# One core, four graph layers: the neighbour stage's subtraction and two steps of the cosine stage move to GpSimd

## The chip, the core and the metric

The kernel runs on one core of a Trainium2 chip. The core's engines are TensorE (PE in the rows), VectorE (DVE), ScalarE (ACT), GpSimd (POOL) and SyncE (SP, which here only starts transfers). Each works through its own list of instructions in order, and they meet at semaphores. The metric is the time of one execution in microseconds of device time.

## What is computed

Four layers over a graph of N = 3327 nodes with 128 features, each followed by a residual sum and a layer norm: an attention layer with 128 heads, a cosine attention, two convolution hops, and a layer that adds to the adjacency matrix the four nearest neighbours of every node. The second and the fourth hold what is changed:

```python
# layer 1: attention with the cosine of the rows
norm2 = jnp.linalg.norm(x, axis=1, keepdims=True)
cos = beta[0] * (x @ x.T) / (norm2 @ norm2.T + 1e-07)
masked = cos + (1.0 - adj) * -1000000000.0
P = jax.nn.softmax(masked, axis=1)
return P @ x
# layer 3: the 4 nearest rows of z, kept as weights and added to the graph
sq = jnp.sum(z * z, axis=-1)
d2 = jnp.maximum(sq[:, None] + sq[None, :] - 2.0 * (z @ z.T), 0.0)
S = jnp.exp(-jnp.sqrt(d2 + 1e-10) / (2.0 * sigma))
ranks = jnp.argsort(jnp.argsort(-S, axis=-1), axis=-1)
S = jnp.where(ranks < k, S, 0.0)
A2 = S + A
out = _lap_mul(A2, x) @ W2 + b2
```

## The kernel before

The program is a row of stages with a barrier after each. The attention stage takes most of the time; the change touches two later ones, `cosine_attention` and `nearest_neighbours`. Both go through the 3327 rows in RT = 26 tiles of 128 rows (the last has 127). A tile is 128 partitions by 3327 columns of fp32; its products come from TensorE in NP = 7 pieces of 512 columns (the last 255) into a ring of PSUM buffers. Every engine has a loop over the tiles written out by hand (`tiles`: two tiles, then a hardware loop over pairs, then the last two), with `t` the tile and `p = t % 2` its buffer. A body of an engine's loop need not hold work of one tile only, and its order is the order of the engine.

**Cosine stage.** DVE's body of tile t (L1583) does, in this order: `multiply_norms(t+1)` (the product of the norms of the next tile, L1536), `correct(t)` (the mask from 0/1 to -1e9/0 in place, L1543; then two operations of a Newton step that sharpens ACT's reciprocal, L1547 and L1550), `finish(t-2)` (the output row of an earlier tile), `scores(t)` (seven pieces from PSUM times beta and the reciprocal, L1562; then mask added and the row maximum taken, L1568). ACT's body of tile t: `probs(t-1)` (softmax's exponential, L1611), `invert(t+1)` (reciprocal as Ln and Exp, L1603 and L1605, a table load ahead of each), `empty(t-1)` (turned scores out of PSUM, L1620). PE's body: `dot(t)`, then `aggregate(t-1)`, which turns the scores and multiplies them with x. GpSimd only copies the tile's columns of x, `own_t` (L1476), for PE. SP loads the tile's rows of the adjacency into `mask[p]` when L1568 of tile t-2 is done.

**Neighbour stage.** DVE's body of tile t is `distances(t)` (seven pieces from PSUM and `squares`, L1951; a clamp, L1955), then `keep(t-1)`: the eight largest (L1962), the last four of them overwritten (L1966), the kept four replaced by zero in a copy `others` (L1969), `near - others` (L1971), which leaves only the kept ones, and their sum with the tile's adjacency and the row sum (L1976). ACT does the square root, the exponential and the next tile's `squares` in between. PE multiplies `own_t` with all columns, seven pieces into six PSUM buffers; its first piece of tile t waits for `own_ready`, which GpSimd's copy of tile t's columns (L1892) raises. SP stores the tile's sum and, once the store has landed, loads the adjacency of tile t+2 into the same buffer.

Line numbers here are those of this kernel; the changed one has its own.

Of the kernel before, what the change touches and what calls it, by code (L numbers as in the profile page):

```python
# [13 lines left out]
N, D = 3327, 128  # L14
# [35 lines left out]
def node_rows(t):  # L50

    return bass.ds(t * 128, width(t))
# [1370 lines left out]
def cosine_attention(nc, sem, adj, beta, gram, x_rows, y_rows):  # L1423
    pieces, groups = banks(N), tile_groups()
    NP, NG = len(pieces), len(groups)
    with ExitStack() as ctx:
# [26 lines left out]
        DS = 4  # L1453
# [71 lines left out]
        def _(dve):  # L1525
# [13 lines left out]
            def correct(t, p):  # L1539
                n, base = width(t), t * DS  # L1540

                dve.wait_ge(loaded[p], count(t, p))
                dve.tensor_scalar(mask[0:n, p, :], mask[0:n, p, :], 1.0, 1.0e9, ALU.subtract, ALU.mult) \  # L1543
                    .then_inc(masked, 1)

                dve.wait_ge(inverse_ready, t * 2 + 2)
                dve.tensor_tensor(product[0:n, p, :], product[0:n, p, :], near_inverse[0:n, p, :], ALU.mult) \  # L1547
                    .then_inc(steps, 1)
                dve.wait_ge(steps, base + 1)
                dve.scalar_tensor_tensor(out=product[0:n, p, :], in0=product[0:n, p, :], scalar=-2.0,  # L1550
                                         in1=near_inverse[0:n, p, :], op0=ALU.add, op1=ALU.mult) \
                    .then_inc(steps, 1)

            def scores(t, p):

                n, base = width(t), t * DS
                dve.wait_ge(steps, base + 2)
# [13 lines left out]
                dve.wait_ge(steps, base + 3)  # L1571
# [270 lines left out]
def nearest_neighbours(nc, sem, adj, gram, graph, row_sums):  # L1842
# [3 lines left out]
    with ExitStack() as ctx:  # L1846
# [5 lines left out]
        near = sb("s_near", [128, 2, N + TOP - KEEP])  # L1852
        others = sb("s_others", [128, N + TOP - KEEP])
# [11 lines left out]
        passed_dve, passed_pool = sem("s_passed_dve"), sem("s_passed_pool")  # L1865
        block = ctx.enter_context(nc.Block())

# [17 lines left out]
        @block.gpsimd  # L1885
        def _(pool):
            def body(t, p):
                n = width(t)
                if after(t, 2):
                    pool.wait_ge(dotted, t * NP - NP)  # L1890
                    pool.sem_inc(passed_pool, 1)
                pool.tensor_copy(own_t[:, p, 0:n], gram.xt[:, node_rows(t)]).then_inc(own_ready, 1)  # L1892

            tiles(pool, body)
# [18 lines left out]
        def _(act):  # L1913
# [8 lines left out]
            def body(t, p):  # L1922
                n = width(t)
                act.wait_ge(clamped, t + 1)
                act.activation(near[0:n, p, 0:N], near[0:n, p, 0:N], ACT.Sqrt).then_inc(rooted, 1)
                act.wait_ge(rooted, t + 1)
                act.activation(near[0:n, p, 0:N], near[0:n, p, 0:N], ACT.Exp, scale=-0.5) \
# [5 lines left out]
            tiles(act, body)  # L1933

        @block.vector
        def _(dve):
            for p in range(2):
                dve.memset(near[:, p, N:], -1.0).then_inc(ends_made, 1)
            dve.wait_ge(ends_made, 2)
# [4 lines left out]
            def distances(t, p):  # L1944
                n = width(t)
                dve.wait_ge(squares_ready, t + 1)
                if not isinstance(t, int) or t < RT - 1:
                    take_square(t + 1, 1 - p)
                for b, (a, w) in enumerate(pieces):
                    dve.wait_ge(dotted, t * NP + (b + 1))  # L1950
                    dve.scalar_tensor_tensor(out=near[0:n, p, a:a + w], in0=dots[0:n, b % 6, 0:w], scalar=-2.0,  # L1951
# [3 lines left out]
                dve.tensor_scalar(near[0:n, p, 0:N], near[0:n, p, 0:N], 0.0, 1e-10, ALU.max, ALU.add) \  # L1955
                    .then_inc(clamped, 1)

            def keep(t, p):
                n, base = width(t), t * 5
                dve.wait_ge(near_ready, t + 1)  # L1960
                dve.sem_inc(passed_dve, 1)
                dve.max(top[0:n, p, :], near[0:n, p, 0:N]).then_inc(stepped, 1)  # L1962
# [13 lines left out]
                dve.tensor_tensor_reduce(out=adj_in[0:n, p, :], in0=near[0:n, p, 0:N], in1=adj_in[0:n, p, :],  # L1976
# [3 lines left out]
                dve.tensor_copy(column_of(row_sums, t), own_sum[0:n, p]).then_inc(stepped, 1)  # L1980

            def body(t, p):
# [6 lines left out]
            tiles(dve, body, end=RT + 1)  # L1989
# [104 lines left out]
```

## Time and profile before

| | |
|---|---|
| median of 3 runs | 22525.88 us (22517.17 to 22533.28) |
| the profiled execution: its own time | 22537.06 us |
| its span, first to last instruction | 22535.4 us |
| busy share of the span | PE 87%, ACT 84%, DVE 74%, POOL 65% |
| cosine stage, from the trace | about 665 us of the span |
| neighbour stage, from the trace | about 630 us of the span |

The profile is that of one execution. Its page gives the busy time of each engine over the whole span, which mixes stages with different limits; the views by stretch of time and the timeline give what an engine did within a stage. A row of the timeline says when an instruction started, how long it took, which line it is and, in brackets, how long its engine had been idle and who ended that.

### The profile page before, as it was taken

To read this page: it belongs to the slowest core of one execution; us is meant where nothing else is said; L and a number is where in the kernel's file an instruction comes from. 1 tells how busy PE (TensorE), PEld (TensorE's weight loads), DVE (VectorE), ACT (ScalarE), POOL (GpSimd) and SP (SyncE) were. 2 spreads that over 40 slices of the span, in tenths; PEclk is the share of its full clock that TensorE was granted. 3 is DMA by queue.
4 is the path that set the end of the run, shared out by engine and by line. 5 is a ranking of instruction groups with operands and counts; after the bars stand their busy time and mean duration, and the time that the engine had idled before them with its cause. 6 is when DMAs were issued, how large, how long until landed. Compare 5 with 4: busy or idle time off the path is not lost. (4 is left out here: it accounts for less than half of the span.)

```text
span 22535.4 us, 707661 instructions
## 1 busy us (share of the span) xinstructions
PE 19611.4 (87%) x195280; PEld 9429.7 (42%) x195280; DVE 16696.7 (74%) x32974; ACT 18875.7 (84%) x34148; POOL 14542.6 (65%) x14546
## 2 busy tenths in 40 slices
PE   4499999999999999999999999999997777766844
PEld 1344443444434444344444444344443444446714
DVE  1488887888878888788888888788885666674182
ACT  1499999999999999999999999999996777553342
POOL 1288887888878888788877888788885555400000
PEclk6799999999999999999999999999998777788967
DMA  6611112111121111211122111211111111312433
GB/s 174 217 61 61 61 61 83 61 61 62 61 82 62 61 61 61 83 61 61 61 77 67 61 61 62 83 61 62 61 61 58 64 64 64 102 67 100 149 130 112
DMA packets 902473, 1761.41 MB, mean 78 GB/s; under 512 B 182713, under 2 KB 642176, under 8 KB 868960
## 3 DMA queue, kind: packets, MB, share of 16 engines
q1 hardware_dynamic: 898487, 1714.23, 23.9%
q0 software_dynamic: 3744, 44.28, 0.6%
q8 instruction: 112, 1.84, 0.0%
q14 instruction: 130, 1.06, 0.0%
HBM read 1545.38 MB, written 212.41 MB: 78 GB/s over the span
## 5 line engine op out<-in xcount | busy, mean ns | idle before, releaser
L940 POOL TENSOR_TENSOR a_probs_t<-a_probs_t,a_adj_f 128x512 f32<-128x512 f32 (+2 forms) x9216 | 12435.1, 1376 | 2740.9 <-ACT a_probs_t L1129 2695.3
L1077 DVE CUSTOM_DVE_ANT_1 a_unused<-a_score,a_adj 128x832 bf16<-128x832 f32 x12288 | 12024.5, 1020 | 2629.0 <-PE a_score L970 2608.4
L1137 ACT ACTIVATE a_probs_t<-a_probs_t 128x512 f32<-128x512 f32 (+2 forms) x9984 | 7542.9, 798 | 0.4 <-POOL a_probs_t L940 0.3
L992 PE MATMUL a_turn<-a_q,a_k 64*128 64x512 f32 (+1 forms) x19968 | 6338.2, 463 | 252.9 <-DMA a_q<-q_planes 82.9
L970 PE MATMUL a_score<-a_k_max,a_q_max 64*128 64x416 f32 x24576 | 5796.8, 399 | 251.6 <-DMA a_q_max<-q_planes 146.1
L1129 ACT ACTIVATE a_probs_t<-a_turn 128x512 f32<-128x512 f32 (+2 forms) x9216 | 5855.4, 690 | 42.0 <-PE a_turn L992 22.4
L1021 PE MATMUL a_acc<-a_probs_t,a_v 128*9 128x256 f32 x79872 | 5631.9, 381 | 2.5 <-ACT a_probs_t L1137 1.6
L1122 ACT ACTIVATE a_probs_t<-a_turn 128x512 f32<-128x512 f32 (+1 forms) x6912 | 4759.8, 703 | 229.7 <-PE a_turn L1003 202.5
L992 PEld LDWEIGHTS a_turn<-a_q,a_k 64*128 64x128 f32 (+1 forms) x19968 | 2807.5, 184 | 3450.1 <-issue 1092.3
L970 PEld LDWEIGHTS a_score<-a_k_max,a_q_max 64*128 64x128 f32 x24576 | 2472.1, 185 | 1692.5 <-issue 847.7
L1003 PE MATMUL a_turn<-a_adj_t,a_thrice_b 128*32 128x512 bf16 x30720 | 2796.9, 389 | 42.2 <-DMA a_adj_t<-a_adj_split 42.2
L1021 PEld LDWEIGHTS a_acc<-a_probs_t,a_v 128*9 128x9 f32 x79872 | 1686.9, 89 | 2376.7 <-ACT a_probs_t L1137 1349.2
L940 POOL TENSOR_TENSOR b_probs_t<-b_probs_t,b_adj_f 128x256 f32<-128x256 f32 (+1 forms) x1536 | 1221.7, 822 | 701.8 <-ACT b_probs_t L1129 686.7
L1096 DVE TENSOR_TENSOR a_probs_t<-a_turn,a_adj_f 128x512 f32<-128x512 f32 x2304 | 1512.5, 684 | 36.2 <-PE a_turn L992 33.0
L1003 PEld LDWEIGHTS a_turn<-a_adj_t,a_thrice_b 128*32 128x32 bf16 x30720 | 657.2, 93 | 1805.7 <-issue 1748.8
L992 PE MATMUL b_turn<-b_q,b_k 64*128 64x256 f32 (+1 forms) x3328 | 916.5, 452 | 550.0 <-DMA b_q<-q_planes 516.7
L1077 DVE CUSTOM_DVE_ANT_1 b_unused<-b_score,b_adj 128x832 bf16<-128x832 f32 x1024 | 1023.4, 1018 | 126.2 <-PE b_score L970 124.5
L1129 ACT ACTIVATE b_probs_t<-b_turn 128x256 f32<-128x256 f32 (+1 forms) x1536 | 600.3, 418 | 605.3 <-PE b_acc L1021 552.3
L1096 DVE TENSOR_TENSOR b_probs_t<-b_turn,b_adj_f 128x256 f32<-128x256 f32 (+1 forms) x1280 | 517.4, 421 | 742.6 <-PE b_turn L992 740.9
L1143 ACT ACTIVATE a_q<-a_turn 32x512 fp32r<-32x512 f32 x1536 | 903.3, 588 | 159.5 <-PE a_turn L1033 122.0
L1077 DVE DVE_READ_ACCUMULATOR2_ANT a_unit_max<- 128x1 f32 x12288 | 1017.5, 83 | 0.0
L1137 ACT ACTIVATE b_probs_t<-b_probs_t 128x512 f32<-128x512 f32 (+2 forms) x1920 | 972.9, 541 | 3.1
(277 smaller groups left out, 12316.8 us busy)
## 6 DMA issues: line engine op xcount, KB each, us to landing
a_k_max<-k_planes SPq DMA_DIRECT2D x1536, 208.0 KB
a_k<-k_planes SPq DMA_DIRECT2D x1536, 208.0 KB
a_v<-v_tiles SPq DMA_DIRECT2D x768, 117.0 KB
hop_rows_in<-in_adj_dram SPq DMA_DIRECT2D x50, 1663.5 KB
b_k_max<-k_planes SPq DMA_DIRECT2D x256, 208.0 KB
b_k<-k_planes SPq DMA_DIRECT2D x256, 208.0 KB
a_q_max<-q_planes SPq DMA_DIRECT2D x1536, 32.0 KB
a_q_max<-q_planes SPq DMA_DIRECT2D x3072, 16.0 KB
```

What stands on the lines that cost most here:

```text
L940: pool.tensor_tensor(ring_of(tiles), ring_of(tiles), adj_of(tiles), ALU.add).then_inc(added_pool, 1)
L970: mm = pe.matmul(score[k % 2][0:ROWS, side, 0:PIECE], q_max[p][rows, j * ROWS:j * ROWS + ROWS], k_max[p][rows, u * PIECE:u * PIECE + PIECE ...
L992: mm = pe.matmul(turn[0:n, SLOTS.index(("Q", w)) % TURNS, 0:CROWS], k_op[p][rows, i * 128:i * 128 + n], q_op[p][rows, :], start=True, stop ...
L1003: mm = pe.matmul(turn[at:at + n, slot, 0:CROWS].rearrange("m (j n) -> m j n", n=ROWS), thrice_b[:, 0:n], adj_t[:, :, plan.place_in_psum(w) ...
L1021: mm = pe.matmul(acc[at:at + VC, :], v_op[p][0:n, tile_of(w), :], probs_t[0:n, w % RING, half * HALF_ROWS:(half + 1) * HALF_ROWS], start=( ...
L1077: dve.tensor_tensor_reduce(out=unused[0:ROWS, k % 2], in0=score[k % 2][0:ROWS, :, 0:PIECE], in1=adj_rows[0:ROWS, j].rearrange("q (s n) -> ...
L1096: dve.tensor_tensor(ring_of(tiles), turn_of(tiles), adj_of(tiles), ALU.add).then_inc(freed["D"], 1)
L1122: act.activation(ring_of(tiles), turn_of(tiles), ACT.Exp, scale=2.0).then_inc(freed["A"], 1)
L1129: act.activation(ring_of(tiles), turn_of(tiles), ACT.Copy).then_inc(freed["B"], 1)
L1137: act.activation(ring_of(tiles), ring_of(tiles), ACT.Exp, scale=2.0).then_inc(raised, 1)
L1143: act.activation(q_op[p][a:b, :], turn[a:b, SLOTS.index(("S", 0)) % TURNS, 0:CROWS], ACT.Copy) \
```

## The change

In the **neighbour stage** the subtraction goes from DVE to GpSimd (`leave_kept`), whose body now is the copy of tile t's columns and then the subtraction of tile t-1. DVE's sum (`add_kept`) of tile t-2 stands between `distances(t)` and `find_kept(t-1)`. `near` has three buffers instead of two, `others` two instead of one, and the loops of DVE, ACT and GpSimd are written out over six tiles (`tiles_by_three`). The loops of PE and SP are as they were. In the **cosine stage** the mask and the first operation of the Newton step go to GpSimd (`refine`), behind its copy of the same tile's columns; DVE waits for them (`refined`) ahead of the second operation. The adjacency's load waits for the same step of DVE as before. Indices of `near` that only change from `p` to `r = t % 3` are left out below.

```diff
-        DS = 4
+        refined = sem("c_refined")
+        DS = 3
...
                 pool.tensor_copy(own_t[:, p, 0:width(t)], gram.xt[:, node_rows(t)]).then_inc(own_ready, 1)
+                refine(t, p)
+
+            def refine(t, p):
+
+                n = width(t)
+                pool.wait_ge(loaded[p], count(t, p))
+                pool.sem_inc(passed_pool, 1)
+                pool.tensor_scalar(mask[0:n, p, :], mask[0:n, p, :], 1.0, 1.0e9, ALU.subtract, ALU.mult) \
+                    .then_inc(masked, 1)
+                pool.wait_ge(inverse_ready, t * 2 + 2)
+                pool.sem_inc(passed_pool, 1)
+                pool.tensor_tensor(product[0:n, p, :], product[0:n, p, :], near_inverse[0:n, p, :], ALU.mult) \
+                    .then_inc(refined, 1)
...
             def correct(t, p):
-                n, base = width(t), t * DS
-
-                dve.wait_ge(loaded[p], count(t, p))
-                dve.tensor_scalar(mask[0:n, p, :], mask[0:n, p, :], 1.0, 1.0e9, ALU.subtract, ALU.mult) \
-                    .then_inc(masked, 1)
-
-                dve.wait_ge(inverse_ready, t * 2 + 2)
-                dve.tensor_tensor(product[0:n, p, :], product[0:n, p, :], near_inverse[0:n, p, :], ALU.mult) \
-                    .then_inc(steps, 1)
-                dve.wait_ge(steps, base + 1)
+                n = width(t)
+
+                dve.wait_ge(refined, t + 1)
                 dve.scalar_tensor_tensor(out=product[0:n, p, :], in0=product[0:n, p, :], scalar=-2.0,
...
-        near = sb("s_near", [128, 2, N + TOP - KEEP])
-        others = sb("s_others", [128, N + TOP - KEEP])
+        near = sb("s_near", [128, 3, N + TOP - KEEP])
+        others = sb("s_others", [128, 2, N + TOP - KEEP])
...
+        def tiles_by_three(eng, body, end=RT):
+
+            sixes = (RT - 4) // 6
+            for t in range(2):
+                body(t, t % 2, t % 3)
+            with eng.Fori(0, sixes) as six:
+                for j in range(2, 8):
+                    body(six * 6 + j, j % 2, j % 3)
+            for t in range(6 * sixes + 2, end):
+                body(t, t % 2, t % 3)
...
+            def leave_kept(t, p, r):
+
+                n = width(t)
+                pool.wait_ge(stepped, t * 3 + 3)
+                pool.sem_inc(passed_pool, 1)
+                pool.tensor_tensor(others[0:n, p, 0:N], near[0:n, r, 0:N], others[0:n, p, 0:N], ALU.subtract) \
+                    .then_inc(kept, 1)
+
+            def body(t, p, r):
+                if not isinstance(t, int) or t < RT:
+                    n = width(t)
+                    if after(t, 2):
+                        pool.wait_ge(dotted, t * NP - NP)
+                        pool.sem_inc(passed_pool, 1)
+                    pool.tensor_copy(own_t[:, p, 0:n], gram.xt[:, node_rows(t)]).then_inc(own_ready, 1)
+                if after(t, 1):
+                    leave_kept(t - 1, 1 - p, (r + 2) % 3)
...
+                if after(t, 3):
+                    dve.wait_ge(kept, t - 2)
+                    dve.sem_inc(passed_dve, 1)
...
-                dve.match_replace(others[0:n, :], top[0:n, p, :], near[0:n, p, :], 0.0).then_inc(stepped, 1)
-                dve.wait_ge(stepped, base + 3)
-                dve.tensor_tensor(near[0:n, p, 0:N], near[0:n, p, 0:N], others[0:n, 0:N], ALU.subtract) \
-                    .then_inc(stepped, 1)
+                dve.match_replace(others[0:n, p, :], top[0:n, p, :], near[0:n, r, :], 0.0).then_inc(stepped, 1)
+
+            def add_kept(t, p):
+                n = width(t)
                 dve.wait_ge(loaded[p], count(t, p))
-                dve.wait_ge(stepped, base + 4)
+                dve.wait_ge(kept, t + 1)
...
                 if not isinstance(t, int) or t < RT:
-                    distances(t, p)
-                if after(t, 1):
-                    keep(t - 1, 1 - p)
+                    distances(t, p, r)
+                if after(t, 2):
+                    add_kept(t - 2, p)
+                if after(t, 1) and (not isinstance(t, int) or t <= RT):
+                    find_kept(t - 1, 1 - p, (r + 2) % 3)
```

On GpSimd, the neighbour stage before: the copies of the tiles' columns, a wait ahead of each, and nothing else (the rows named ISA, REGISTER_ALU and BRANCH are waits, semaphore steps and loop control).

```order
L1892 COPY s_own_t<-z_xt 128x128 x2
L38 UNCONDITIONAL_BRANCH
L38 ISA
L1892 ISA
L1892 COPY s_own_t<-z_xt 128x128
L1890 ISA
L1892 ISA
L1892 COPY s_own_t<-z_xt 128x128
```

On GpSimd, the same place in the changed kernel, from inside its loop over six tiles.

```order
L1919 COPY s_own_t<-z_xt 128x128
L1908 ISA
L1910 TENSOR_TENSOR s_others<-s_near,s_others 128x3327
L1917 ISA
L1919 ISA
L1919 COPY s_own_t<-z_xt 128x128
```

Between two copies there now stands a subtraction over 3327 columns, with its wait for DVE (L1908) ahead of it.

On DVE, the neighbour stage before, the body of tile 1 (`distances(1)`, then `keep(0)`).

```order
L1951 SCALAR_TENSOR_TENSOR s_near<-s_dots,s_squares 128x512 x6
L1951 SCALAR_TENSOR_TENSOR s_near<-s_dots,s_squares 128x255
L1955 TENSOR_SCALAR s_near<-s_near 128x3327
L1962 MAX s_top<-s_near 128x8
L1966 MEMSET s_top 128x4
L1969 MATCH_REPLACE s_others<-s_top,s_near 128x3331
L1971 TENSOR_TENSOR s_near<-s_near,s_others 128x3327
L1976 ISA s_adj_in,s_own_sum<-s_near,s_adj_in 128x3327
```

On DVE, the changed kernel, from the last piece of `distances(t)` in its loop to the end of the body.

```order
L1983 SCALAR_TENSOR_TENSOR s_near<-s_dots,s_squares 128x255
L1987 TENSOR_SCALAR s_near<-s_near 128x3327
L2005 ISA
L2006 REGISTER_ALU
L2008 ISA s_adj_in,s_own_sum<-s_others,s_adj_in 128x3327
L2008 ISA s_own_sum 128x1
L2012 ISA
L2012 COPY row_sums<-s_own_sum 128x1
L1994 MAX s_top<-s_near 128x8
L1995 ISA
L1998 MEMSET s_top 128x4
L2001 MATCH_REPLACE s_others<-s_top,s_near 128x3331
```

The subtraction is gone, the sum (L2008) has moved ahead of the search, and the replacement (L2001) is now the last instruction of the body; behind it come the pieces of the next tile.

## Rows read from the trace of the kernel before

**Rows 1.** Stretches: us, busy PE, PEld, DVE, ACT, POOL (count), granted clock, DMA share, GB/s.

```profile
19825.00:20490.00 665.00, 450.92 (x2394) 318.36 (x2394) 519.99 (x444) 402.88 (x338) 8.14 (x29) 0.83 0.19 67
21500.00:22130.00 630.00, 228.11 (x364) 91.68 (x364) 539.55 (x445) 297.24 (x129) 7.57 (x26) 0.64 0.36 138
```

**Rows 2.** Timeline, one tile of the neighbour stage, DVE: start, duration, line, operation.

```profile
21761.25 4.01 DVE L1951 SCALAR_TENSOR_TENSOR s_near<-s_dots,s_squares 128x512 f32<-128x512 f32 x7
21765.29 1.89 DVE L1955 TENSOR_SCALAR s_near<-s_near 128x3327 f32<-128x3327 f32 x1
...
21774.83 3.62 DVE L1971 TENSOR_TENSOR s_near<-s_near,s_others 128x3327 f32<-128x3327 f32 x1
21778.64 3.63 DVE L1976 CUSTOM_DVE_ANT_0 s_adj_in<-s_near,s_adj_in 128x3327 f32<-128x3327 f32 x1 [0.19 <-DVE s_near L1971]
```

**Rows 3.** Timeline, first tile of the neighbour stage: GpSimd's copy, PE's products, DVE's clamp.

```profile
21501.30 0.52 POOL L1892 COPY s_own_t<-z_xt 128x128 f32<-128x128 f32 x2 [17.82 <-POOLq L2013]
...
21501.65 8.41 PE L1907 MATMUL s_dots<-z_xt,s_own_t 128*128 128x512 f32 x14 [7.45 <-POOL s_own_t L1892]
...
21510.72 1.89 DVE L1955 TENSOR_SCALAR s_near<-s_near 128x3327 f32<-128x3327 f32 x1
```

**Rows 4.** Groups by line and shape, GpSimd: count, busy us, mean ns, idle before.

```profile
L940 POOL TENSOR_TENSOR a_probs_t<-a_probs_t,a_adj_f 128x512 f32<-128x512 f32 x7680 | 9691.4, 1285 | 2104.8 <-ACT a_probs_t L1129 2060.2 <-DMA a_adj_f<-a_adj_turned 3.2
L940 POOL TENSOR_TENSOR a_probs_t<-a_probs_t,a_adj_f 128x1024 f32<-128x1024 f32 x768 | 1832.2, 2386 | 1.0 <-DMA a_adj_f<-a_adj_turned 0.6 <-issue 0.3
...
L546 POOL TENSOR_TENSOR ta_rest<-ta_whole,ta_part 128x1280 f32<-128x1280 f32 x24 | 62.3, 2595 | 188.2 <-ACT ta_part L610 180.4 <-PE ta_turn_f L588 7.8
```

**Rows 5.** Timeline, end of the neighbour stage: the last store ahead, the last load, DVE.

```profile
22042.00 0.35 SPq L1872 DMA_DIRECT2D graph<-s_adj_in  x1
...
22047.40 0.26 SPq L1878 DMA_DIRECT2D s_adj_in<-in_adj_dram  x1
...
22055.69 3.62 DVE L1971 TENSOR_TENSOR s_near<-s_near,s_others 128x3327 f32<-128x3327 f32 x1
...
22113.48 3.62 DVE L1976 CUSTOM_DVE_ANT_0 s_adj_in<-s_near,s_adj_in 127x3327 f32<-127x3327 f32 x1 [38.84 <-DMA s_adj_in<-in_adj_dram]
```

**Rows 6.** Timeline, cosine stage, DVE: one tile, then the same line 13 tiles later.

```profile
20085.93 1.95 DVE L1536 TENSOR_SCALAR c_product<-x_square_along,c_own_norm 128x3327 f32<-128x3327 f32 x1
20087.80 1.89 DVE L1543 TENSOR_SCALAR c_mask<-c_mask 128x3327 f32<-128x3327 f32 x1
...
20093.26 3.63 DVE L1550 SCALAR_TENSOR_TENSOR c_product<-c_product,c_near_inverse 128x3327 f32<-128x3327 f32 x1
...
20097.50 2.07 DVE L1562 SCALAR_TENSOR_TENSOR c_score<-c_dots,c_beta_all,c_product 128x512 f32<-128x512 f32 x3
...
20105.19 3.63 DVE L1568 CUSTOM_DVE_ANT_0 c_score<-c_score,c_mask 128x3327 f32<-128x3327 f32 x1 [0.22 <-DVE c_score L1562]
...
20385.71 1.96 DVE L1536 TENSOR_SCALAR c_product<-x_square_along,c_own_norm 127x3327 f32<-127x3327 f32 x1
```

**Rows 7.** Timeline, the same tile, ACT: scores emptied, softmax, reciprocal's last step.

```profile
20081.46 1.11 ACT L1620 ACTIVATE c_score_t<-c_turn 128x512 f32<-128x512 f32 x2 [3.63 <-PE c_turn L1504]
...
20089.13 3.06 ACT L1611 ACTIVATE c_score<-c_score,c_neg_peak 128x3327 f32<-128x3327 f32 x1
...
20097.88 2.98 ACT L1605 ACTIVATE c_near_inverse<-c_near_inverse 128x3327 f32<-128x3327 f32 x1
```

**Rows 8.** Stretch of the same tile, columns of rows 1: the adjacency load's end.

```profile
20092.00:20093.00 1.00, 0.73 (x2) 0.00 (x0) 1.00 (x1) 0.98 (x3) 0.00 (x0) 1.00 0.06 27
```

**Rows 9.** Timeline, first stage: GpSimd's cast alone, then DVE and GpSimd at one time.

```profile
70.06 1.04 POOL L215 CAST p_part<-p_full 128x1024 fp32r<-128x1024 f32 x1 [5.20 <-ACT p_full L201]
...
80.63 1.23 DVE L216 TENSOR_TENSOR p_part<-p_full,p_part 128x1024 f32<-128x1024 f32 x1
...
81.26 1.48 POOL L215 CAST p_part<-p_full 128x1024 fp32r<-128x1024 f32 x1 [7.64 <-ACT p_full L201]
```

**Rows 10.** Groups by line and shape, DVE, attention stage.

```profile
L1096 DVE TENSOR_TENSOR a_probs_t<-a_turn,a_adj_f 128x512 f32<-128x512 f32 x2304 | 1512.5, 684 | 36.2 <-PE a_turn L992 33.0 <-DMA a_adj_f<-a_adj_turned 3.0
```

More of the change, by code:

```diff
@@ L1886, in _ @@
         def _(pool):
-            def body(t, p):
+            def leave_kept(t, p, r):
                 n = width(t)
[L1889 to L1894, printed above, removed]
+                pool.wait_ge(stepped, t * 3 + 3)
[11 more added lines that the diff above has]
+                    leave_kept(t - 1, 1 - p, (r + 2) % 3)
+            tiles_by_three(pool, body, end=RT + 1)
         @block.tensor
@@ L1920, in add_squares, with body @@
                                bias=own_square[0:n, p]).then_inc(squares_ready, 1)
-            def body(t, p):
+            def body(t, p, r):
                 n = width(t)
                 act.wait_ge(clamped, t + 1)
-                act.activation(near[0:n, p, 0:N], near[0:n, p, 0:N], ACT.Sqrt).then_inc(rooted, 1)
+                act.activation(near[0:n, r, 0:N], near[0:n, r, 0:N], ACT.Sqrt).then_inc(rooted, 1)
                 act.wait_ge(rooted, t + 1)
-                act.activation(near[0:n, p, 0:N], near[0:n, p, 0:N], ACT.Exp, scale=-0.5) \
+                act.activation(near[0:n, r, 0:N], near[0:n, r, 0:N], ACT.Exp, scale=-0.5) \
                     .then_inc(near_ready, 1)
@@ L1932, in _, with distances @@
             add_squares(0, 0)
-            tiles(act, body)
+            tiles_by_three(act, body)
         @block.vector
         def _(dve):
-            for p in range(2):
-                dve.memset(near[:, p, N:], -1.0).then_inc(ends_made, 1)
-            dve.wait_ge(ends_made, 2)
+            for r in range(3):
+                dve.memset(near[:, r, N:], -1.0).then_inc(ends_made, 1)
+            dve.wait_ge(ends_made, 3)
             def take_square(t, p):
                 dve.tensor_copy(own_square[0:width(t), p], column_of(gram.square, t)).then_inc(square_ready, 1)
-            def distances(t, p):
+            def distances(t, p, r):
                 n = width(t)
                 dve.wait_ge(squares_ready, t + 1)
+                if after(t, 3):
+                    dve.wait_ge(kept, t - 2)
+                    dve.sem_inc(passed_dve, 1)
                 if not isinstance(t, int) or t < RT - 1:
@@ L1950, in distances @@
                     dve.wait_ge(dotted, t * NP + (b + 1))
-                    dve.scalar_tensor_tensor(out=near[0:n, p, a:a + w], in0=dots[0:n, b % 6, 0:w], scalar=-2.0,
+                    dve.scalar_tensor_tensor(out=near[0:n, r, a:a + w], in0=dots[0:n, b % 6, 0:w], scalar=-2.0,
                                              in1=squares[0:n, p, a:a + w], op0=ALU.mult, op1=ALU.add) \
@@ L1954, in distances, with find_kept @@
                 dve.wait_ge(subtracted, t * NP + NP)
[L1955 removed]
+                dve.tensor_scalar(near[0:n, r, 0:N], near[0:n, r, 0:N], 0.0, 1e-10, ALU.max, ALU.add) \
                     .then_inc(clamped, 1)
[L1958 to L1959 removed]
+            def find_kept(t, p, r):
+                n, base = width(t), t * 3
                 dve.wait_ge(near_ready, t + 1)
                 dve.sem_inc(passed_dve, 1)
[L1962 removed]
+                dve.max(top[0:n, p, :], near[0:n, r, 0:N]).then_inc(stepped, 1)
                 dve.wait_ge(stepped, base + 1)
@@ L1979, in keep, with body @@
                 dve.wait_ge(graph_ready, t + 1)
-                dve.tensor_copy(column_of(row_sums, t), own_sum[0:n, p]).then_inc(stepped, 1)
-            def body(t, p):
+                dve.tensor_copy(column_of(row_sums, t), own_sum[0:n, p]).then_inc(summed, 1)
+            def body(t, p, r):
                 if not isinstance(t, int) or t < RT:
-                    distances(t, p)
-                if after(t, 1):
-                    keep(t - 1, 1 - p)
+                    distances(t, p, r)
[3 more added lines that the diff above has]
+                    find_kept(t - 1, 1 - p, (r + 2) % 3)
             take_square(0, 0)
-            tiles(dve, body, end=RT + 1)
+            tiles_by_three(dve, body, end=RT + 2)
 def store_output(nc, sem, x_rows, out):
```

8 lines of the change are left out of this document (4 added, 4 removed).

## Prediction

> **What bounds the kernel now.** The page gives a span of 22535.4 us, which mostly belongs to the attention stage, and nothing there changes. So I read the two changed stages apart. In the view by stretches [rows 1] DVE is busy 540 of 630 us in the neighbour stage and 520 of 665 us in the cosine stage, while GpSimd has 8 us of work in each. DVE is the bound of both, and the idea of handing it less is sound as far as shares go. What it costs is decided by order, so the timeline comes next.
>
> Neighbour stage [rows 2]: DVE runs without a gap. The seven pieces start at 21761.25, the clamp at 21765.29, the subtraction at 21774.83 and the sum at 21778.64. From here to tile 24's subtraction at 22055.69 [rows 5] are 13 tiles, so one takes 21.6 us. The pieces take only 4.0 us because TensorE had filled the PSUM ring long before. At the stage's start the ring is empty [rows 3]: from the copy of the columns (21501.30) to the first product (21501.65) pass 0.35 us, and from there to the clamp (21510.72) 9.07 us, because now the pieces come at TensorE's pace.
>
> Cosine stage [rows 6]: from one tile's norms to those 13 tiles later pass 299.8 us, 23.06 us each. Here DVE waits a little for TensorE within the pieces (20097.50 to 20105.19), and ACT has 3.63 us of idle time per tile [rows 7].
>
> **Neighbour stage, what moves.** DVE loses the subtraction, which with the wait behind it takes 21774.83 to 21778.64, 3.81 us a tile [rows 2]. GpSimd gains it, and there it stands between two copies of columns. That is where the new wait comes from: the copy for tile t+1 is queued behind the subtraction of tile t-1, this one waits for the replacement at the end of DVE's body of tile t, and DVE's next body begins with pieces that TensorE can't make without that copy. So the search of one tile, the subtraction, the copy, the products and the next distances run one behind the other, and nothing hides the subtraction. The three buffers of distances and the sum a tile later loosen other links, not this one.
>
> GpSimd's time for 128x3327 with two fp32 inputs is not in the trace. Its multiply takes 1.285 us for 512 columns and 2.386 for 1024 [rows 4], 2.15 ns a column, which gives 7.3 us for 3327; the subtraction of 1280 columns takes 2.595, at that rate 6.7 us. I take 7.2, by the two shapes of one line, and keep 6.7 to 7.4.
>
> The new period, each term from a row: GpSimd wakes, 0.2 (as DVE's 0.19 behind its own subtraction) [rows 2]; the subtraction, 7.2; the copy and the first product, 0.4 with its semaphore step, and products and distances from an empty ring, 9.1 [rows 3]; from the clamp to the end of the replacement 9.5 (21765.29 to 21774.83), and the sum that now stands between them, 3.63 with its two short followers, 3.9 [rows 2]. That is 30.3 us in place of 21.6: 8.7 more, over 24 bodies (tiles 2 to 25), 209 us.
>
> The end: the last load of 127 rows is issued at 22047.40 and the sum starts at 22113.48 [rows 5], 66.1 us after the issue and 38.84 us of them bare waiting. So the stage's end goes with that issue. It was 8.3 us ahead of tile 24's subtraction (22055.69). Now the sum of tile 23 comes in DVE's body of tile 25, ahead of a search of 7.7 us (the 9.5 less the clamp), and its store takes 5.4 (22042.00 to 22047.40): 2.3 us ahead of the same place. Another 6 us. **Neighbour stage: +215 us**, with bounds +203 (6.7 for the subtraction) to +220 (7.4).
>
> **Cosine stage, what moves.** DVE loses 5.46 us a tile (20087.80 to 20093.26) [rows 6], leaving 17.6. GpSimd gains a mask and a multiply of 7.2. For the mask the nearest row is its one-input cast, 1.04 us for 1024 columns [rows 9], at that rate 3.4 us; the upper bound is the two-input price, 7.3. Neither is on DVE's list, but DVE waits for the multiply ahead of L1550, and the multiply waits for ACT's reciprocal.
>
> Whether these 11 us run beside DVE is the open price. The rows show one half of it [rows 9]: GpSimd's cast takes 1.04 us alone; begun at 81.26, while DVE's two-input subtraction runs from 80.63 to 81.86, it takes 1.48 and ends at 82.74, 0.88 after DVE's end. It did its 1024 columns only when DVE was through. DVE's operations with one input in PSUM are free of this: 684 ns for 512 columns [rows 10] beside a busy GpSimd, much the pace of the pieces of rows 2. The other half, DVE held while GpSimd runs, no row shows. By symmetry I take it as full.
>
> Then one tile goes like this, from the start of DVE's body. The adjacency load, started by the sum before, is over after 6.3 us (20085.8 to 20092.1) [rows 6, 8]. The mask runs from 6.4 to 9.8, beside pieces from PSUM. ACT begins its softmax with the body now, since it no longer has emptying left to do then, and has the next reciprocal 11.7 us later (20089.13 to 20100.86) [rows 7]. The multiply runs from 11.7 to 18.9. DVE has done norms, Newton step and pieces by 14.0, but its sum with the mask (L1568) has two inputs in SBUF and starts at 18.9; with its followers it takes 4.1. The period is 23.0 in place of 23.06: what DVE gave away comes back as a held instruction. At the start the first tiles cost about 6 more (two multiplies at 7.2 for 3.6, nothing ahead to hide them), and behind the last load the mask and the multiply take 10.6 in place of 5.46, 5 more. **Cosine stage: +11 us.** A mask of up to 5.2 us would still be hidden; at 7.3 the multiply ends 2.1 later, +50 over 24 tiles.
>
> The Trainium skill, "SBUF — State Buffer", section "SBUF: two separate sides", says that VectorE and GpSimd share a port pair by an exclusive lock for the whole instruction, against VectorE's operations with two SBUF inputs or in a two-port mode; that is the full hold taken above, and if it holds in one direction only, the first rival below is the outcome.
>
> **Sum.** The profiled execution's 22537.06 + 215 + 11 = 22763; against the median of 22525.88, which the forecast is for, **22752 us**, 1.0% slower. The terms that could err alone (the subtraction's rate, 0.3 us of semaphores a tile) keep this case within 22730 to 22775.
>
> **The rivals.**
>
> *DVE isn't held by GpSimd.* Then the multiply hides, and ACT is the next bound: its 23.06 less 3.63 idle is 19.4 us [rows 7], 3.6 less a tile, over 23 tiles 83 us; with the first tile (+4) and the end (+5) -74. Total 22525.88 + 215 - 74 = 22667. For it: every DVE row beside a busy GpSimd that I have is undisturbed [rows 10], but all of those read PSUM. Against: rows 9. Chance 0.20.
>
> *The mask costs like a two-input operation*, with the hold: +50, 22802. Against: the cast of rows 9 is twice as fast a column. Chance 0.06.
>
> *The neighbour stage keeps its PSUM ring full*, the case that ends faster. Its place is the copy of the next tile's columns on GpSimd. If that copy ran ahead of the subtraction, TensorE would have its pieces ready as in rows 2, and DVE's body would be 21.6 - 3.8 = 17.8 us: -91 us over 24 tiles without the hold, and with it some -20, since the subtraction would hold the clamp. With the cosine stage at -74 to +11 the total is 22360 to 22520. The point from which it decides is that TensorE starts before the subtraction ends; a fast subtraction doesn't do it, as even at zero the chain is 30.3 - 7.2 = 23.1 us, longer than 21.6. Against it stands the order of GpSimd's instructions. Chance 0.03.
>
> *TensorE stays at the lower clock in the neighbour stage.* Its granted clock there is 0.64 on average [rows 1] and it will be idle longer. Of its two levels, 1.2 and 2.4 GHz, the lower would then serve all seven pieces; I estimate the 8.41 us of products in rows 3 at some 11 by that, 2.5 us a tile, +60 us: 22812. Against: rows 3 began after 7.45 idle us and took 9.07 with the clock rising on the way. Chance 0.05.
>
> **How the numbers follow.** The forecast has 0.66, the rivals 0.20, 0.06, 0.03 and 0.05. The range from 22650 to 22800 takes in the forecast and the first rival with its spread, and leaves out the others. A measurement of this kernel tells some 0.2%, 45 us, from no change. Slower by more: 0.96; within it: 0.02; faster: 0.02.
>
> **What would show it.** In the changed kernel's neighbour stage: a GpSimd subtraction near 7.2 us right behind each replacement, DVE idle some 10 us ahead of the first pieces with the release by TensorE, a tile in 30 us. In the cosine stage: GpSimd's multiply near 7.2 us in the middle of the pieces, and L1568 starting when it ends, or taking longer than 3.63 us; if DVE's rows stay at 3.6 beside it and a tile takes 19.5 us, the first rival is right. The prediction is wrong altogether if the first piece of a tile starts right behind the replacement.

## The result, and the profile after

The changed kernel takes 22838.11 us (median of 4 runs, 22828.63 to 22844.29) beside 22529.58 us for the kernel before (22517.17 to 22537.53) on the same chip: a ratio of 1.0137, with the interval 1.0122 to 1.0152. It is slower, as forecast, but by 309 us and not by 226, and so it lies 38 us above the predicted range.

Between the same marks in both traces (the identity that the cosine stage builds first, the first copy of columns in the neighbour stage, the root behind that stage) the cosine part grew by 108.7 us and the neighbour part from 683.3 to 877.2 us, by 193.9. The forecast was 11 and 215. So one stage came out 21 us too dear, and the other almost 100 us too cheap.

The view by stretches of the changed kernel, in the columns of [rows 1]: first a stretch of the cosine stage, then one of the neighbour stage.

```profile
19829.00:20603.00 774.00, 447.38 (x2394) 316.81 (x2394) 598.76 (x392) 402.88 (x339) 671.86 (x81) 0.78 0.16 57
21613.00:22437.00 824.00, 212.06 (x364) 89.58 (x364) 455.19 (x420) 297.23 (x129) 179.61 (x52) 0.61 0.27 106
```

In the neighbour stage DVE now has only 455 us of work in 824, and GpSimd 180: no engine is near full, which is what a chain looks like. In the cosine stage GpSimd is the fullest engine, with 672 us of 774. Worse, DVE has *more* busy time there than before (599 us against 520 in [rows 1]) although it has 52 instructions fewer: its instructions got longer.

**Neighbour stage.** One tile in the timeline of the changed kernel (start, duration, engine, line and operation; in brackets the idle time before it and what ended it), DVE from the end of one replacement to the next:

```profile
21851.83 3.61 DVE L2001 MATCH_REPLACE8 s_others<-s_top,s_near 128x3331 f32<-128x3331 f32 x1
...
21865.29 0.69 DVE L1983 SCALAR_TENSOR_TENSOR s_near<-s_dots,s_squares 128x512 f32<-128x512 f32 x1 [9.78 <-PE s_dots L1936]
21866.99 0.69 DVE L1983 SCALAR_TENSOR_TENSOR s_near<-s_dots,s_squares 128x512 f32<-128x512 f32 x1 [1.01 <-PE s_dots L1936]
...
21872.61 1.89 DVE L1987 TENSOR_SCALAR s_near<-s_near 128x3327 f32<-128x3327 f32 x1
21874.42 3.62 DVE L2008 CUSTOM_DVE_ANT_0 s_adj_in<-s_others,s_adj_in 128x3327 f32<-128x3327 f32 x1
...
21882.41 3.61 DVE L2001 MATCH_REPLACE8 s_others<-s_top,s_near 128x3331 f32<-128x3331 f32 x1
```

and GpSimd in the same place:

```profile
21855.63 7.19 POOL L1910 TENSOR_TENSOR s_others<-s_near,s_others 128x3327 f32<-128x3327 f32 x1 [23.20 <-DVE s_others L2001]
21862.76 0.29 POOL L1919 COPY s_own_t<-z_xt 128x128 f32 x1
21886.20 6.07 POOL L1910 TENSOR_TENSOR s_others<-s_near,s_others 128x3327 f32<-128x3327 f32 x1 [23.16 <-DVE s_others L2001]
21892.21 0.29 POOL L1919 COPY s_own_t<-z_xt 128x128 f32 x1
```

Read in order of time this is the chain of the prediction: the replacement ends at 21855.44, the subtraction starts 0.19 later, the copy of the next tile's columns follows it at 21862.76, the first distances come at 21865.29 after 9.78 idle us released by TensorE, and the clamp at 21872.61. In [rows 2] the seven pieces came without a gap. The stage's end is as in [rows 5], later: the last load is issued at 22354.37 and the sum starts at 22420.33, 66 us after it, 44 of them waiting.

```profile
22354.37 0.25 SPq L1896 DMA_DIRECT2D s_adj_in<-in_adj_dram  x1
```

```profile
22420.33 3.62 DVE L2008 CUSTOM_DVE_ANT_0 s_adj_in<-s_others,s_adj_in 127x3327 f32<-127x3327 f32 x1 [44.49 <-DMA s_adj_in<-in_adj_dram]
```

**Cosine stage.** GpSimd in the timeline of the changed kernel, one tile and the next:

```profile
20122.00 14.71 POOL L1485 TENSOR_SCALAR c_mask<-c_mask 128x3327 f32<-128x3327 f32 x1
20136.79 9.78 POOL L1489 TENSOR_TENSOR c_product<-c_product,c_near_inverse 128x3327 f32<-128x3327 f32 x1
20146.51 1.96 POOL L1477 COPY c_own_t<-x_xt 128x128 f32 x1
20148.55 14.71 POOL L1485 TENSOR_SCALAR c_mask<-c_mask 128x3327 f32<-128x3327 f32 x1
```

There is no idle time in these rows: from mask to mask 26.55 us pass, where a tile took 23.06 before [rows 6]. GpSimd is the bound, and its long pole is the mask. What it takes with nothing beside it shows at the last tile, where DVE has run dry:

```profile
20550.72 11.46 POOL L1485 TENSOR_SCALAR c_mask<-c_mask 127x3327 f32<-127x3327 f32 x1 [56.98 <-DMA c_mask<-in_adj_dram]
20562.26 7.19 POOL L1489 TENSOR_TENSOR c_product<-c_product,c_near_inverse 127x3327 f32<-127x3327 f32 x1
```

And DVE over the same tile:

```profile
20113.57 8.20 DVE L1550 TENSOR_SCALAR c_product<-x_square_along,c_own_norm 128x3327 f32<-128x3327 f32 x1
20121.69 3.70 DVE L1557 SCALAR_TENSOR_TENSOR c_product<-c_product,c_near_inverse 128x3327 f32<-128x3327 f32 x1
...
20126.03 2.07 DVE L1569 SCALAR_TENSOR_TENSOR c_score<-c_dots,c_beta_all,c_product 128x512 f32<-128x512 f32 x3
...
20133.49 6.00 DVE L1575 CUSTOM_DVE_ANT_0 c_score<-c_score,c_mask 128x3327 f32<-128x3327 f32 x1 [0.22 <-DVE c_score L1569]
...
20139.82 8.50 DVE L1550 TENSOR_SCALAR c_product<-x_square_along,c_own_norm 128x3327 f32<-128x3327 f32 x1
```

Lay the two over one another and each engine is seen to wait *inside* its instructions. The mask begins at 20122.00, DVE's second Newton operation (L1557) ends at 20125.39; 20125.39 and 11.46 are 20136.85, and the mask's recorded end is 20136.71. The multiply begins at 20136.79, DVE's sum (L1575) ends at 20139.49; plus 7.19 is 20146.68, recorded 20146.57. The norms (L1550), 1.95 us in the kernel before, begin at 20139.82 beside that multiply, end at 20148.32, 1.75 us after its end, and so take 8.50; a tile earlier they took 8.20. ACT, which waits for these norms, gets 3.49 us of idle time ahead of its logarithm, the first half of its reciprocal:

```profile
20121.80 2.98 ACT L1610 ACTIVATE c_near_inverse<-c_product 128x3327 f32<-128x3327 f32 x1 [3.49 <-DVE c_product L1550]
```

So the tile is 11.46 + 7.19 + 0.29 = 18.9 us of GpSimd's own work (the copy's 0.29 is its time in the neighbour stage) and some 7.5 in which DVE holds it.

### The profile page after: what moved, and what is told of

Same layout as the page of the kernel before. It is cut to its first block and busy times, and to the rows that moved or that the text cites. A ratio compares the mean times of both kernels' runs of the same rounds, so it can differ in the third digit from the quotient of the medians.

```text
span 22842.6 us, 707589 instructions
## 1 busy us (share of the span) xinstructions
PE 19598.0 (86%) x195280; PEld 9430.7 (41%) x195280; DVE 16692.6 (73%) x32897; ACT 18876.0 (83%) x34148; POOL 15381.5 (67%) x14624
```

## Experiments

Two theories stood at the start. *The hold*: DVE and GpSimd exclude each other for whole instructions, in both directions, and the neighbour stage's loss is a chain through GpSimd's queue. *The rival*: DVE isn't held, and what costs is only the order, or GpSimd's own time. Each run is compared with runs of the kernel before on the same chip (22546.14 us for `n_only`, `c_only`, `c_mult_only` and `n_copy_first`, 22539.32 us for `n_reordered`, `c_mask_only` and `c_mask_one`).

### n_only: the neighbour stage's change alone

The cosine stage goes back to the kernel before.

```diff
-                refine(t, p)
...
+                dve.wait_ge(loaded[p], count(t, p))
+                dve.tensor_scalar(mask[0:n, p, :], mask[0:n, p, :], 1.0, 1.0e9, ALU.subtract, ALU.mult) \
+                    .then_inc(masked, 1)
+
+                dve.wait_ge(inverse_ready, t * 2 + 2)
+                dve.tensor_tensor(product[0:n, p, :], product[0:n, p, :], near_inverse[0:n, p, :], ALU.mult) \
+                    .then_inc(steps, 1)
```

> The neighbour stage as changed, the cosine stage as before. The changed kernel's trace puts the neighbour stage at 877.2 us against 683.3 before, first copy to the next stage's square root. If the two parts don't touch each other: +194 us against the kernel before, a tile near 29.4 us, GpSimd's subtraction 6.1 to 7.2 us with DVE idle behind each replacement. If the two stages share a cost (longer code, a clock that carries over), it comes out elsewhere.

Measured: 22734.11 us, ratio 1.0085 (1.0068 to 1.0102), +188 us.

### c_only: the cosine stage's change alone

The neighbour stage goes back to the kernel before.

```diff
-                if after(t, 1):
-                    leave_kept(t - 1, 1 - p, (r + 2) % 3)
...
+                dve.wait_ge(stepped, base + 3)
+                dve.tensor_tensor(near[0:n, p, 0:N], near[0:n, p, 0:N], others[0:n, 0:N], ALU.subtract) \
+                    .then_inc(stepped, 1)
```

> The cosine stage as changed, the neighbour stage as before. By the changed kernel's trace +109 us: a tile of 26.5 us, GpSimd without a gap, its mask 11.5 us of own work, its multiply 7.2, and 7.5 us a tile in which it is held by DVE's two-input operations. If the parts touch each other, another sum than +109 and +194 together 303.

Measured: 22652.17 us, ratio 1.0046 (1.003 to 1.0063), +106 us. Together the parts give 294 of the 309 us; the missing 15 lie within the intervals of the two ratios, some 38 us each way. No action of one stage on the other shows beyond that, and the split read from the trace (194 and 109) agrees with the times.

### c_mult_only: only the multiply by GpSimd

The mask is DVE's again, where it stood in the kernel before. This is the change's cosine part without the operation that had been priced wrongly; the diff is against `c_only`.

```diff
-                pool.wait_ge(loaded[p], count(t, p))
-                pool.sem_inc(passed_pool, 1)
-                pool.tensor_scalar(mask[0:n, p, :], mask[0:n, p, :], 1.0, 1.0e9, ALU.subtract, ALU.mult) \
-                    .then_inc(masked, 1)
...
+                dve.wait_ge(loaded[p], count(t, p))
+                dve.tensor_scalar(mask[0:n, p, :], mask[0:n, p, :], 1.0, 1.0e9, ALU.subtract, ALU.mult) \
+                    .then_inc(masked, 1)
```

> Only the Newton step's first multiply on GpSimd, the mask back on DVE, the neighbour stage as before. Theory of the exclusive hold, as in the prediction's working with the mask off GpSimd: the multiply runs from the reciprocal (11.7 us into DVE's body) to 18.9, the sum with the mask can't start before, a tile of 23.0 us as before, total within +-15 us of the kernel before. Theory that only the mask's price hurt and the hold costs nothing: DVE's body is 19.4 us, ACT's 19.4, -75 us.

Measured: 22541.62 us, ratio 0.9999 (0.999 to 1.0009), no change. The interval is some 21 us each way, so a gain of 75 us would have shown. GpSimd's and DVE's rows of the timeline of this kernel:

```profile
20112.49 7.22 POOL L1485 TENSOR_TENSOR c_product<-c_product,c_near_inverse 128x3327 f32<-128x3327 f32 x1 [12.12 <-ACT c_near_inverse L1612]
20119.67 3.68 POOL L1477 COPY c_own_t<-x_xt 128x128 f32 x1
```

```profile
20115.12 1.23 DVE L1569 SCALAR_TENSOR_TENSOR c_score<-c_dots,c_beta_all,c_product 128x512 f32<-128x512 f32 x2 [0.96 <-PE c_dots L1503]
20116.58 6.63 DVE L1575 CUSTOM_DVE_ANT_0 c_score<-c_score,c_mask 128x3327 f32<-128x3327 f32 x1 [0.22 <-DVE c_score L1569]
```

DVE was relieved of 3.6 us a tile, and gained nothing: its sum, 3.63 us in [rows 6], starts at 20116.58 while the multiply runs and ends 3.50 us after the multiply's end (20119.71). The pieces, which read PSUM, come at their usual 0.6 to 0.75 us beside it. And the copy of 128 columns, 0.29 us by itself, takes 3.68, until that sum is through. The hold is there, in both directions, and the first rival is out: it wanted -75 us.

### n_copy_first: the next tile's columns copied ahead of the subtraction

The neighbour change alone, with GpSimd's body in another order; the diff is against `n_only`.

```diff
+            def copy_own(t, p):
+                n = width(t)
+                if after(t, 2):
+                    pool.wait_ge(dotted, t * NP - NP)
+                    pool.sem_inc(passed_pool, 1)
+                pool.tensor_copy(own_t[:, p, 0:n], gram.xt[:, node_rows(t)]).then_inc(own_ready, 1)
+
...
+                if not isinstance(t, int) or t < RT - 1:
+                    copy_own(t + 1, 1 - p)
                 if after(t, 1):
                     leave_kept(t - 1, 1 - p, (r + 2) % 3)
 
+            copy_own(0, 0)
```

> The neighbour stage as changed, but GpSimd copies the columns of tile t+1 ahead of the subtraction of tile t-1; the cosine stage as before. If the queue on GpSimd made the chain, TensorE's pieces are there when DVE wants them and the +194 us go. With the hold: the clamp, which runs at two elements a cycle, waits for the subtraction's end, takes some 4 to 5 us instead of 1.9, a tile of 20.3 us, -20 to -35 us against the kernel before. Without the hold: 17.8 us a tile, -91 us. If the chain has another cause: still near +194 us.

Measured: 22512.8 us, ratio 0.9985 (0.9976 to 0.9995), -33 us. One reordered copy turns +188 into -33, so the chain of the prediction, through the copy behind the subtraction, is the whole loss of the neighbour stage. The gain is a third of the -91 that DVE's lighter list is worth, and the timeline of this kernel says why, first on GpSimd, then on DVE:

```profile
21770.58 6.08 POOL L1903 TENSOR_TENSOR s_others<-s_near,s_others 128x3327 f32<-128x3327 f32 x1 [11.64 <-DVE s_others L1998]
21776.60 1.95 POOL L1911 COPY s_own_t<-z_xt 128x128 f32 x1
```

```profile
21770.38 4.00 DVE L1980 SCALAR_TENSOR_TENSOR s_near<-s_dots,s_squares 128x512 f32<-128x512 f32 x7
21774.41 3.99 DVE L1984 TENSOR_SCALAR s_near<-s_near 128x3327 f32<-128x3327 f32 x1
```

The pieces take 4.00 us beside the subtraction, as in [rows 2]. The clamp, 1.89 us in the changed kernel, takes 3.99 and ends 1.74 after the subtraction's end (21776.66); behind a subtraction of 7.21 us it took 5.12.

### n_reordered: the subtraction beside what it doesn't hold

If the hold falls on the clamp and spares the pieces, DVE should have the pieces and something else that is spared between the replacement and the clamp. DVE's body became: clamp of tile t, sum of t-2, replacement of t-1, pieces of t+1, search of t. Copies and squares go two tiles ahead. The cosine stage is that of the kernel before, and the diff is against `n_only`.

```diff
-                if not isinstance(t, int) or t < RT - 1:
-                    add_squares(t + 1, 1 - p)
+                if not isinstance(t, int) or t < RT - 2:
+                    add_squares(t + 2, p)
...
+                if not isinstance(t, int) or t < RT - 2:
+                    copy_own(t + 2, p)
...
-                    distances(t, p, r)
+                    clamp(t, r)
                 if after(t, 2):
                     add_kept(t - 2, p)
                 if after(t, 1) and (not isinstance(t, int) or t <= RT):
-                    find_kept(t - 1, 1 - p, (r + 2) % 3)
+                    replace_kept(t - 1, 1 - p, (r + 2) % 3)
+                if not isinstance(t, int) or t < RT - 1:
+                    distances(t + 1, 1 - p, (r + 1) % 3)
+                if not isinstance(t, int) or t < RT:
+                    find_kept(t, p, r)
```

> The neighbour stage rewritten so that the subtraction has work beside it that it doesn't hold: DVE's body of tile t is clamp of t, sum of t-2, replacement of t-1, then the pieces of t+1 from PSUM and the eight largest of t; GpSimd's copies run two tiles ahead; the cosine stage as before. By the theory of the hold, only DVE's operations with two SBUF inputs or at two elements a cycle are stopped, and pieces and search (4.1 + 3.8 us) are neither: the subtraction of 6.1 to 7.2 us fits beside them, the clamp stays at 1.9 us, a tile takes 21.5 - 3.8 = 17.7 us, -85 us against the kernel before. If GpSimd holds every DVE operation that reads SBUF, the search is held too and the tile stays near 21 us, -15 us.

Measured: 22438.67 us (22421.00 to 22443.21), ratio 0.9955 (0.9941 to 0.9968), -101 us, the fastest of all these kernels. In its timeline, GpSimd and then DVE:

```profile
21706.99 6.08 POOL L1903 TENSOR_TENSOR s_others<-s_near,s_others 128x3327 f32<-128x3327 f32 x1 [10.85 <-DVE s_others L2006]
21713.00 0.29 POOL L1911 COPY s_own_t<-z_xt 128x128 f32 x1
```

```profile
21699.15 3.62 DVE L2013 CUSTOM_DVE_ANT_0 s_adj_in<-s_others,s_adj_in 128x3327 f32<-128x3327 f32 x1
...
21706.78 4.00 DVE L1982 SCALAR_TENSOR_TENSOR s_near<-s_dots,s_squares 128x512 f32<-128x512 f32 x7
21710.70 3.61 DVE L1996 MAX8 s_top<-s_near 128x8 f32<-128x3327 f32 x1
...
21714.49 1.90 DVE L1989 TENSOR_SCALAR s_near<-s_near 128x3327 f32<-128x3327 f32 x1
21716.30 3.62 DVE L2013 CUSTOM_DVE_ANT_0 s_adj_in<-s_others,s_adj_in 128x3327 f32<-128x3327 f32 x1
```

Pieces and search run at 4.00 and 3.61 us beside the subtraction, as they did in the kernel before (4.01 and 3.62), and cover all of it, the clamp keeps its 1.90, and from sum to sum pass 17.15 us, against 21.6 before. Here the subtraction on GpSimd adds nothing to the rows of DVE. The search reads SBUF and isn't held, so the second case of the expectation (-15 us) is out; the first had 17.7 us a tile and -85 us, and why the tile is half a microsecond shorter still wasn't taken apart.

### c_mask_only: only the mask by GpSimd

The cosine stage's other half: the multiply stays with DVE. The neighbour stage is that of the kernel before, and so is what the diff stands against.

```diff
+                pool.wait_ge(loaded[p], count(t, p))
+                pool.sem_inc(passed_pool, 1)
+                pool.tensor_scalar(mask[0:n, p, :], mask[0:n, p, :], 1.0, 1.0e9, ALU.subtract, ALU.mult) \
+                    .then_inc(masked, 1)
...
-                dve.wait_ge(loaded[p], count(t, p))
-                dve.tensor_scalar(mask[0:n, p, :], mask[0:n, p, :], 1.0, 1.0e9, ALU.subtract, ALU.mult) \
-                    .then_inc(masked, 1)
```

> Only the mask on GpSimd, the multiply back on DVE, the neighbour stage as before. Theory of the exclusive hold: GpSimd's mask (11.5 us) and copy (0.3) and DVE's four operations of that kind (1.95 + 3.62 + 3.62 + 3.62 = 12.8) can't overlap, their sum is 24.6 us, a tile of 24.6 to 25.6 against 23.0, +40 to +65 us. Theory that the mask's length alone matters: it fits into DVE's 21.2 us body behind its load (6.3 + 11.5 = 17.8 us), -35 us.

Measured: 22557.53 us, ratio 1.0008 (0.9999 to 1.0017), +18 us, an interval that just takes in no change: neither the +40 to +65 of the hold, as I had summed it, nor the -35 without. GpSimd and DVE in this kernel's timeline:

```profile
20100.49 13.38 POOL L1485 TENSOR_SCALAR c_mask<-c_mask 128x3327 f32<-128x3327 f32 x1 [7.28 <-DMA c_mask<-in_adj_dram]
20113.92 2.86 POOL L1477 COPY c_own_t<-x_xt 128x128 f32 x1
```

```profile
20098.92 3.63 DVE L1556 SCALAR_TENSOR_TENSOR c_product<-c_product,c_near_inverse 128x3327 f32<-128x3327 f32 x1
...
20110.32 6.31 DVE L1574 CUSTOM_DVE_ANT_0 c_score<-c_score,c_mask 128x3327 f32<-128x3327 f32 x1 [0.22 <-DVE c_score L1568]
...
20122.79 3.62 DVE L1556 SCALAR_TENSOR_TENSOR c_product<-c_product,c_near_inverse 128x3327 f32<-128x3327 f32 x1
```

The hold is plain again: the mask waits for L1556 to end at 20102.55 and then takes its 11.3; L1574, begun at 20110.32, takes 6.31. But L1574 ends 2.76 us after the mask's recorded end (20113.87), less than the 3.6 that it needs alone. So DVE gets through some 0.8 us before the mask's record ends, and a sum of strict turns is too long by that: over 24 tiles some 20 us, which is about the distance from +18 to the near end of what was expected. This tile takes 23.87 us, and from tile 1 to tile 23 it is 23.72 on average, where 24.6 at least was expected and 23.06 is the time before.

### c_mask_one: the mask with one arithmetic step

The mask is adjacency times 1e9 in place of (adjacency - 1) times 1e9, so the subtraction of 1 is left out of what it computes; all else is as in `c_only`. It tells how GpSimd's price depends on the steps within one instruction.

```diff
-                pool.tensor_scalar(mask[0:n, p, :], mask[0:n, p, :], 1.0, 1.0e9, ALU.subtract, ALU.mult) \
+                pool.tensor_scalar(mask[0:n, p, :], mask[0:n, p, :], 1.0e9, None, ALU.mult) \
```

> The cosine stage as changed, but GpSimd's mask is one operation, adj times 1e9, with the subtraction of 1 left out, which shifts all of a row's masks alike; the neighbour stage as before. It asks what makes GpSimd's mask take 11.46 us, 3.4 ns a column, where its cast takes 1.0 and its two-input multiply 2.2. If the price goes by arithmetic steps: some 5 to 6 us, and a tile near 23.5 us, +10 to +25 us in all. If it goes by the form of the instruction: 11.4 us again, a tile of 26.5 us, +106 us.

Measured: 22586.48 us, ratio 1.0023 (1.0013 to 1.0033), +47 us, between the two expectations. The group of the mask in this kernel (times in ns, shortest, median and longest):

```profile
L1485 POOL TENSOR_SCALAR c_mask<-c_mask x26: 8636/12000/12007, 19836.5 to 20489.1; 128x3327 f32<-128x3327 f32 x25, 127x3327 f32<-127x3327 f32 x1
```

Free, the mask takes 8.64 us with one step (the shortest of the group, and the length in the last two tiles) and 11.46 with two. So the second step costs 2.82 us, and the two explanations share the price: without it there are still 8.64 us, more than the multiply of two inputs takes (7.19). GpSimd's list per tile is 12.00 + 10.15 + 1.95 = 24.1 us, still longer than the 23.06 of before, and still without a gap.

## Why the prediction was right and wrong

**The chain of the neighbour stage: right.** Each of its steps is in the rows after: the wake-up, the subtraction, the copy right behind it (0.29 us), products from an empty ring (from the copy to the clamp 9.85 us in the tile shown, where the sum had 9.5), the sum between clamp and search. `n_copy_first` shows that nothing else made the loss. The term that was mis-sized is above all the subtraction: 7.2 us was taken (the two shapes that it went by give 7.3), with 6.7 as the low end, and it is 7.19 in 13 and 6.08 in 12 of the 25 full tiles, 6.65 on average. The period is 29.47 us (24 steps from 21649.72 to 22356.99), not 30.3: 7.87 more than before and not 8.7, times 24 = 189 us. Over these 24 steps the subtraction gives back 0.57 us a tile, and copy, ring and pieces 0.27 (9.23 us on average from the subtraction's end to the clamp, 9.5 in the sum): some 14 and 6 us. With the last load, which moved by 6 us in the sum, this is the stage's +194; the bounds of 203 to 220 missed it by 9 us, because only the subtraction was given a range. Some 6 of these 9 us are ring and pieces, and 2 the subtraction.

**The hold between DVE and GpSimd: right, in both directions.** Half of it was in [rows 9], the other half was taken by symmetry, a guess that came true. `c_mult_only` and `n_copy_first` show both halves with nothing else in the way, and the first rival, with its chance of 0.20, is false. The Trainium skill, "SBUF — State Buffer", section "Who interferes with whom", says that a VectorE operation in a two-port mode and a GpSimd operation exclude each other, that the one issued first has the shared pair of ports for the whole instruction, that VectorE's operations with two SBUF inputs contend with a GpSimd operation that reads SBUF, and that those with at most one SBUF input outside the two-port modes are spared. The runs agree on what is held and what is spared: sum, norms and clamp are held (3.63 to 6.63 us in `c_mult_only`, 1.95 to 8.20 in the changed kernel, 1.89 to 3.99 in `n_copy_first`), the pieces and the search beside the subtraction are not (4.00 and 3.61 in `n_reordered`). By the record it isn't quite the whole instruction: behind the mask of the changed kernel the sum ends 2.78 us after the recorded end, and it takes 3.62 alone.

**The mask: the step that failed.** The prediction put it as: "For the mask the nearest row is its one-input cast, 1.04 us for 1024 columns [rows 9], at that rate 3.4 us; the upper bound is the two-input price, 7.3." It is 11.46 us, more than three times the value taken and half again the upper bound. One input is not what makes an operation cheap on GpSimd: the cast of [rows 9] does no arithmetic, the mask's second step alone costs 2.82 us for 3327 columns, and with one step it is still 8.64. What makes up these 8.64 us stays open. All the rest followed. The sum had said itself where the mask begins to matter (5.2 us); at 11.46 GpSimd's own 18.9 us and the 7.5 in which DVE holds it are longer than DVE's body, and GpSimd became the bound: 26.55 us a tile for 23.06, 24 times 3.5 = 84 us. Behind the last load, mask and multiply are 18.7 us and not 10.6, 13 us more than the 5.46 of before; the remaining 12, by difference, lie at the stage's start. With the mask left to DVE (`c_mult_only`) the cosine stage cost nothing (-4), close to the 23.0 for 23.06 of the prediction's tile; its term for the reciprocal, 11.7 us into the body, was 11.8 (20100.67 to 20112.49).

Set into the prediction's own sum, 11.46 us would not have given the right time either: each us above 5.2 was counted in full, 6.3 a tile or 150 us, where 84 were measured. Strict turns count too much: DVE's three held operations take 1.95, 3.70 and 3.62 us, which with 18.9 make 28.2, and the tile is 26.55. The rows of the changed kernel show where the 1.66 us between them go. From each recorded end to the next they give 3.62 us (L1557), 11.32 (mask), 2.78 (L1575), 7.08 (multiply) and 1.75 (norms), together 26.55: the sum behind the mask saves 0.84, the norms behind the multiply 0.20, mask, multiply and L1557 themselves 0.14, 0.11 and 0.08, and the copy's 0.29 isn't in the chain at all. [rows 9] had a sign of it: the cast ended 0.88 us after DVE's end and takes 1.04 alone.

**The other rivals.** The mask at the price of a two-input operation had the right direction and too small a size (+50). TensorE at its lower clock for all seven pieces didn't come: from the copy to the clamp pass 9.3 us on average over 24 tiles, 10.0 at most, and not the 12 that it meant, with a granted clock of 0.61 over the stretch against 0.64 in [rows 1]. In part it is there. The tile shown above, by stretches in the columns of [rows 1]:

```profile
21865.00:21868.70 3.70, 3.70 (x6) 1.59 (x5) 1.38 (x2) 0.00 (x0) 0.00 (x0) 0.50 0.00 0
21868.70:21872.60 3.90, 3.25 (x8) 1.24 (x7) 3.09 (x5) 0.00 (x0) 0.00 (x0) 0.95 0.00 0
```

TensorE had been idle for 21.90 us ahead of these products. The granted clock is 0.50 (1.2 GHz) at first, where the pieces come 1.70 us apart, and then mostly 1 (2.4 GHz), where the distance comes down to 0.86.

The case that ends faster was described with its condition, the copy ahead of the subtraction, and `n_copy_first` and `n_reordered` met the condition: -33 and -101 us, where the prediction had -20 with the hold and -91 without. Only the changed kernel doesn't do it.

**The range.** Its upper end, 22800, was put just under the 22802 that the sum gives for a mask at its upper bound, with a chance of 0.06, and that bound was none. A row for a different operation, two-input or not, says little about an operation whose form no row of the trace shows, and the price should have been left open upward.

## What to carry to other kernels

Before an operation is handed to an engine with idle time, read what stands behind it in that engine's queue: a copy of 0.29 us behind the subtraction cost 190 us, and moving that copy gave it all back. Then put the moved operation beside work of the other engine that it doesn't hold (here distances out of PSUM and the search), for beside the wrong neighbour the gain is eaten by instructions that wait inside their own duration, and shares of busy time don't show that. And price an operation on GpSimd by a row of that very form, one-input or not; where there is none, work out at what price that engine becomes the bound, and let the range reach beyond it.

## What the hardware showed that was not expected

- GpSimd's `tensor_scalar` on 3327 fp32 columns takes 8.64 us with one arithmetic step and 11.46 with two, while its `tensor_tensor` takes 7.19: 2.6, 3.4 and 2.2 ns a column. DVE does the two-step form in 1.89.
- GpSimd's subtraction takes 7.19 or 6.08 us for the same shape and types, in a pattern over six tiles that is the same in `n_only`, `n_copy_first` and `n_reordered`. Six is also the period of three buffers of `near` with two of `others`, so it may go with which of them are read and written; that wasn't tried, and the cause stays open.
- An engine that is held shows no idle time. DVE's busy time in the cosine stage went up by 79 us with less work. The test is to compare the mean duration of a line, not its share.
- The end of GpSimd's mask in the record is some 0.8 us later than the point at which DVE goes on (DVE's sum, 3.62 us alone, ends 2.76 to 2.78 us after it, and 3.50 us after a multiply's end). Whether the record is late or the release early isn't settled.
